# Sheaf stage of a four-layer graph network: 55 one-hot columns a chunk in place of 50, and where they run

### What is the reference?

```python
xs, xd = x[src], x[dst]                       # 16 features each
def reflection(a, b):
    h = relu(concatenate([a, b], axis=1) @ W1.T + b1)      # 32 -> 64
    return h @ W2.T + b2                                   # 64 -> 16
F_s = householder(reflection(xs, xd))         # I - 2 v v^T / |v|^2
F_d = householder(reflection(xd, xs))
L_sd = -einsum('eki,ekj->eij', F_s, F_d)
coef = deg_inv_sqrt[src] * deg_inv_sqrt[dst]
msg_s = coef[:, None] * einsum('eij,ej->ei', L_sd, xd)
msg_d = coef[:, None] * einsum('eji,ej->ei', L_sd, xs)
out = x - zeros_like(x).at[src].add(msg_s) - zeros_like(x).at[dst].add(msg_d)
return relu(out)
```

### What does the change do?

55 columns of a chunk go the one-hot way and 70 through the scatter. Five of them run in each of the eight groups, and the remaining fifteen behind the last group, while VectorE reflects. The lane values get a third buffer, indexed by the block of five within the chunk; the float values for the one-hot columns move from a buffer of their own into the unused part of the vectors' buffer. VectorE no longer waits, ahead of the reflection, until all columns of the chunk before are summed.

```diff
-MT = 50
+MT = 55
...
+    def lane_buffer(self, o, b, t):
+        return (b * (o.mt // ACCS) + t) % 2 if o.lanes == 2 else t % o.lanes
+
     def lane_values(self, v, o, k, b, t, parts):
-        n = o.mt // ACCS
-        r = (b * n + t) % 2
-        if not (first(k, 1) and t < 2):
-            v.wait_ge(o.s_tile, k * o.mt + (t - 1) * ACCS)
+        r = self.lane_buffer(o, b, t)
+        if not (first(k, 1) and t < o.lanes):
+            free = t - o.lanes + 1
+            v.wait_ge(o.s_tile, k * o.mt + (free if o.lanes == 2 else max(free, 0)) * ACCS)
...
-            tiles = [range(q * MT // SG, (q + 1) * MT // SG) for q in range(SG)]
-            opens = [[t for t in range(MT // ACCS) if t * ACCS in tiles[q]] for q in range(SG)]
+            tiles = [range(q * ACCS, (q + 1) * ACCS) for q in range(SG)]
+            late_tiles = range(SG * ACCS, MT)
+            opens = [range(q, q + 1) for q in range(SG)] + [range(SG, MT // ACCS)]
...
-            VP = sb("matmul_values", [P, MT, D])
+            VP = V[:].rearrange("p c f -> p (c f)")[:, EQC * DW:EQC * DW + MT * D].rearrange("p (c f) -> p c f", f=D)
...
                             second(3)
+                        if not first(k, 1):
+                            for i in late_tiles:
+                                self.tile_sum(pe, o, k - 1, 1 - b, i)
                         pe.wait_ge(s_val, k + 1)
...
                             if not first(k, 1) and q + 1 < SG:
                                 ahead(q + 1)
+                        if not first(k, 1):
+                            for i in late_tiles:
+                                self.onehot_act(a, o, k - 1, 1 - b, i)
...
                             if not first(k, 1):
-                                if q + 1 < SG:
-                                    ahead(q + 1)
+                                ahead(q + 1)
...
-                        if not first(k, 1):
-                            v.wait_ge(o.s_tile, k * MT)
                         w(v.tensor_scalar(n2[:], n2[:], 1e-24, None, ALU.max))
```

### What does the profiler show before the change?

One profiled execution on the slowest core, in us unless ns is written; L12 is line 12 of the kernel. 1 busy time (PEld: TensorE's weight loads), 2 busy tenths in 40 slices (PEclk: granted clock), 3 DMA queues, 4 the chain that ended last, 5 costly groups with the idle time before them and its releaser, 6 DMA issues. The chain is left out here.

```text
span 27384.3 us, 206288 instructions
## 1 busy us (share of the span) xinstructions
PE 10673.4 (39%) x61414; PEld 7318.9 (27%) x61414; DVE 9052.7 (33%) x15004; ACT 8400.1 (31%) x8986; POOL 20052.3 (73%) x17824
## 2 busy tenths in 40 slices
PE   0000000100000057777776676749998874000004
PEld 0000000100000034444444444436666653000003
DVE  2333333222222133333333333324433322333331
ACT  0000000000000035555555555638888860000001
POOL 5777776677777577777777777568888863777775
PEclk9999999555555568888888778869999987555557
DMA  2111111111111112222222222123333324666664
GB/s 79 30 30 36 30 30 31 18 27 27 27 30 27 22 29 29 29 29 29 29 29 29 32 36 30 22 49 49 51 50 50 49 24 131 204 207 203 203 207 123
DMA packets 2038400, 1639.07 MB, mean 60 GB/s; under 512 B 868362, under 2 KB 1838548, under 8 KB 2020260
## 3 DMA queue, kind: packets, MB, share of 16 engines
q0 software_dynamic: 1061008, 588.28, 15.9%
q10 hardware_dynamic: 818050, 577.62, 6.4%
q1 hardware_dynamic: 158354, 460.98, 4.9%
HBM read 938.69 MB, written 686.90 MB: 59 GB/s over the span
## 5 line engine op out<-in xcount | busy, mean ns | idle before, releaser
L1199 POOL DMA_INDIRECT acc<-column_sums,sum_rows x4000 | 6639.9, 1660 | 1441.3 <-issue 1179.9
L717 POOL DMA_INDIRECT gathered<-gat_table,src_index x6250 | 6052.3, 968 | 2053.5 <-issue 2053.5
L1141 PE MATMUL node_sums<-placed_row,lane_values 128*128 128x392 bf16 x27000 | 5155.9, 345 | 1193.0 <-ACT placed_row L1129 1079.8
L1419 POOL DMA_INDIRECT gathered<-sheaf_table,src_index x3125 | 3156.4, 1010 | 1233.5 <-issue 875.7
L2137 POOL DMA_INDIRECT gathered<-message_table,src_index x3125 | 3062.1, 980 | 984.7 <-issue 951.7
L1127 ACT ACTIVATE placed_row<-iota_rows,src_row_negative 128x1568 bf16<-128x1568 f32 x2250 | 3582.3, 1592 | 269.7 <-PE node_sums L1141 205.4
L1141 PEld LDWEIGHTS node_sums<-placed_row,lane_values 128*128 128x128 bf16 x27000 | 2620.1, 103 | 3477.1 <-ACT placed_row L1129 1558.0
L1129 ACT ACTIVATE placed_row<-placed_row 128x1568 bf16<-128x1568 bf16 x2250 | 3397.5, 1510 | 71.1
L829 PE MATMUL histogram<-high_onehot,low_onehot 128*128 128x98 bf16 x3125 | 368.4, 279 | 7793.2 <-DVE high_onehot L743 7793.2
L816 ACT ACTIVATE decays<-decays 128x375 f32<-128x375 f32 (+1 forms) x50 | 20.6, 412 | 8226.1 <-DVE weights L787 8226.1
L829 PEld LDWEIGHTS histogram<-high_onehot,low_onehot 128*128 128x128 bf16 x3125 | 235.1, 131 | 7926.3 <-DVE high_onehot L743 7926.3
(11 more groups left out here) (397 smaller groups left out, 17322.3 us busy)
## 6 DMA issues: line engine op xcount, KB each, us to landing
message_rows<-gathered ACTq DMA_DIRECT2D x250, 1600.0 KB
src_rows<-src_rows SPq DMA_DIRECT2D x225, 640.0 KB
src_rows<-src_rows SPq DMA_DIRECT2D x125, 960.0 KB
gathered<-gat_table,src_index POOLq DMA_INDIRECT x6250
gat_rows<-scanned ACTq DMA_DIRECT2D x25, 3375.0 KB
acc<-column_sums,sum_rows POOLq DMA_INDIRECT x4000, 3.1
gat_rows<-scanned ACTq DMA_DIRECT2D x25, 2125.0 KB, 6.8
start_values<-starts SPq DMA_DIRECT2D x50, 1062.5 KB, 5.0
```

The source lines that it names most:

```text
L717: g.indirect_dma_start(G[b][:, j, :], None, tab, bass.IndirectOffsetOnAxis(ap=IX[b][:, j:j + 1], axis=0)).then_inc(s_g[b], 16)
L1141: last = pe.matmul(o.acc[:, m, 0:Q8 // 4], lane, o.OW[r][:, m * (Q8 // 4):(m + 1) * (Q8 // 4)], start=first(k, 1) and i == 0 and part == 0 ...
L1199: g.indirect_dma_start(self.acc[i], bass.IndirectOffsetOnAxis(ap=o.IXS[b][:, j:j + 1], axis=0), o.SV[b][:, j, :], None, compute_op=ALU.add ...
L1419: g.indirect_dma_start(G[b][:, j, :], None, self.tab17, bass.IndirectOffsetOnAxis(ap=IX[b][:, j:j + 1], axis=0)).then_inc(s_g[b], 16)
```

### How long did it take before?

| | |
|---|---|
| time, median of 3 runs | 27402.7 us (27401.45 to 27413.41) |
| profiled execution | 27386.06 us, span 27384.3 us |
| TensorE matmul busy | 10673.4 us (39%) |
| VectorE busy | 9052.7 us (33%) |
| ScalarE busy | 8400.1 us (31%) |
| GpSimd busy | 20052.3 us (73%) |

### Did it help?

New time over old: 0.9847, so faster.

| | before | after |
|---|---|---|
| time, median | 27402.08 us (27401.3 to 27413.41, 4 runs) | 26996.21 us (26926.43 to 27011.54, 4 runs) |
| profiled execution | 27386.06 us | 26926.43 us |

The ratio is 0.9847, 95% interval 0.9835 to 0.9859: 406 us or 1.5% faster. Measured again on another occasion it was 0.9849 (0.9833 to 0.9865).

What follows compares the result with a forecast made beforehand. The serial chain bounds a chunk before the change, GpSimd after it: 517 us over 23 chunks plus 30 us less 15 us gives -532 us, 26870 us; with 20 us on top 26890 us, range 26810 to 27000 us.

Steps and rivals of the forecast that it cites:

- Ten columns fewer in the groups take 30 us off the chain: Eight groups of a chunk: at 3.03 us a column, ten of 50 columns leaving shorten the serial chain by 30 us.
- Fifteen late columns hide behind the reflection: During VectorE's reflection: 45 us of late columns beside a 42 us gap of TensorE and ScalarE add next to nothing.
- The fear that they would be added in full: Late columns not overlapping the reflection: 45 us added against 30 us removed a chunk, 27780 us; chance of slower 0.03.
- Equality sums can only get shorter: After the reflection: TensorE stays busy ahead of the 36 us of sums, which ran at clock 0.50 after idling.
- GpSimd becomes the bound: Sheaf stage: with the chain at 297 us or less, GpSimd's 304 us bounds a chunk; 22.5 us gained, not 30.
- the 10 us that the forecast took from their rows: GpSimd's scatters in a chunk: five fewer, of 1691 + 305 ns each, take 10 us off its work.
- GpSimd needs 304 us a chunk: GpSimd's gathers and scatters after the change: 314 us less 10 us for five scatters, 304 us a chunk.
- the 20 us put on top for busier neighbours: Allowance on the whole time for GpSimd running beside busier neighbours: 20 us added to 26870 us.
- The 314 us taken as GpSimd's work: GpSimd's work a chunk before the change: 164 us on 125 gathers plus 150 us on 75 scatters.
- A chunk before took 326.5 us: Sheaf stage before the change: chunk period of 326.5 us, from 957 gathers in 2500 us at 125 a chunk.
- the expected 22.5 us a chunk: Sheaf stage: gain per chunk from 326.5 us to 304 us, 517 us over 23 chunks.
- Last chunk and tail: End of the stage: the last chunk, without a gather behind it, gains about 30 us; five more columns afterwards cost 15 us.

### Why was the prediction right, and where its sum was off?

The forecast was 26890 us, within 26810 to 27000 us, and faster. The time was 26996 us, inside by 4 us. The way and the mechanism were right; that the median still fell inside the range was luck, as two terms were off in the same direction, by 35 and 74 us, and two of the kernel's executions took 27000 and 27012 us. The steps, one by one:

**The main cause.** Before the change a serial chain of eight groups, reflection, equality sums and closing steps set a period of 325.0 us, and GpSimd waited some 11 to 12 us a chunk for it. The change took ten of 50 one-hot columns out of the groups and laid fifteen beside VectorE's reflection, which shortened the chain to about 291 us. GpSimd could not follow, and its issuing of indirect DMAs became the bound at 307.2 us. So 18 us a chunk were gained, not the 34 us by which the chain got shorter. With 20 scatters a chunk left out of the changed kernel the period fell on to 290.7 us and the time to 26577 us; the same omission in the kernel before gave a ratio of 0.9997 (0.9987 to 1.0006). One tells that GpSimd binds after the change, the other that it did not before.

**Ten columns fewer in the groups take 30 us off the chain: right.** From the gathered rows' arrival to the reflection a chunk took 232.7 us before and takes 200.8 us, 31.9 us less (means over the 22 steady chunks).

**Fifteen late columns hide behind the reflection: right.** The last one's matmuls start at 14152.54 us and run 2.16 us; the equality sums start at 14154.54 us. From the end of the groups to VectorE's first comparison it takes 42.1 us before and 42.2 us after. The fear that they would be added in full, for 27780 us, found nothing in the trace.

**Equality sums can only get shorter: right, and worth little.** TensorE came to them with a granted clock of 0.98 (2.4 GHz) instead of 0.50 (1.2 GHz). But after four of 17 rounds it was back at 0.50, although matmul records cover 27.92 of the next 28.80 us. The sums took 36.45 us before and take 33.7 us, and that is hidden under GpSimd now. The gain needs the late columns to reach up to the sums: with ten late columns in place of fifteen TensorE was idle for 16 us ahead of them, and they took 36.45 us again.

**GpSimd becomes the bound: right, and the heart of the matter.** Whoever counts the 30 us off the chain alone comes to 700 us for 23 chunks; measured were 406. With 50 columns in the new order, five more scatters each chunk, the time was 27162 us and the period 317.1 us: 9.9 us for five scatters, against the 10 us that the forecast took from their rows. Of the 17.8 us that a period got shorter, the new order alone is thus worth 7.9 us, and the five columns moved off the scatter 9.9 us. By the profiled executions that is 224 and 236 us. The medians give 230 us for the order (27392 to 27162 us) and leave some 175 of the 406 us for the count.

**GpSimd needs 304 us a chunk: the term that was off.** It is 307.2 us, and that is 3.2 x 23 = 74 us of time; the 20 us put on top for busier neighbours were too few. The 314 us taken as GpSimd's work had been measured while it paused 11 to 12 us a chunk. With the same 75 scatters and no pause it is 317.1 us. The groups over the 22 steady chunks (10257.5 to 17408.3 us before, 10221.9 to 16980.0 us after) show where the 3.2 us lie:

```profile
L1199 POOL DMA_INDIRECT acc<-column_sums,sum_rows x1654 | 2794.2, 1689 | 518.2 <-issue 499.8 <-DVEq L1632 14.4 <-DMA acc<-column_sums,sum_rows 4.0
L1419 POOL DMA_INDIRECT gathered<-sheaf_table,src_index x2747 | 2778.6, 1012 | 1062.7 <-issue 759.1 <-DVEq L1632 231.2 <-DMA acc<-column_sums,sum_rows 72.3
```
```profile
L1424 POOL DMA_INDIRECT gathered<-sheaf_table,src_index x2750 | 2859.9, 1040 | 838.1 <-issue 759.5 <-DMA acc<-column_sums,sum_rows 78.6
L1203 POOL DMA_INDIRECT acc<-column_sums,sum_rows x1542 | 2594.3, 1682 | 469.9 <-issue 462.0 <-DMA acc<-column_sums,sum_rows 5.2 <-ACT products L1529 2.7
```

The mean of a gather rose from 1012 to 1040 ns, 3.5 us in 125; a scatter's fell from 1689 to 1682 ns, 0.5 us in 70; and the gap that lay inside the pause before adds 0.3 us. Together that is the 3.2 us within rounding. In the 22 chunks 41 of GpSimd's instructions ran over by more than 2 us (22 in the kernel before), all of them beside VectorE operations with two SBUF inputs: 28 beside additions in the reflection, 13 beside the scans and the first comparison. Here are two views of the changed kernel's timeline, first GpSimd, then VectorE:

```profile
14117.34 0.94 POOL L1424 DMA_INDIRECT gathered<-sheaf_table,src_index  x1 [0.30 <-issue]
14118.58 5.03 POOL L1424 DMA_INDIRECT gathered<-sheaf_table,src_index  x1 [0.30 <-issue]
14123.92 2.66 POOL L1203 DMA_INDIRECT acc<-column_sums,sum_rows  x1 [0.31 <-issue]
14126.88 1.92 POOL L1203 DMA_INDIRECT acc<-column_sums,sum_rows  x1 [0.30 <-issue]
14129.10 1.55 POOL L1203 DMA_INDIRECT acc<-column_sums,sum_rows  x1 [0.30 <-issue]
```
```profile
14114.12 4.32 DVE L1604 TENSOR_TENSOR products<-vectors,vectors_ps 128x4000 f32<-128x4000 f32 x1
14118.47 4.33 DVE L1606 TENSOR_TENSOR src_dst<-src_dst,products 128x4000 f32<-128x4000 f32 x1
14122.83 2.24 DVE L1607 TENSOR_TENSOR products<-vectors,src_dst 128x2000 f32<-128x2000 f32 x1
14125.11 2.24 DVE L1608 TENSOR_TENSOR products<-vectors,src_dst 128x2000 f32<-128x2000 f32 x1
14127.39 4.32 DVE L1609 TENSOR_REDUCE dots<-products 128x250 f32<-128x4000 f32 x1
```

The gather that meets the 4.33 us addition of two SBUF tensors takes 5.03 us in place of 0.94 us. The one before, beside an equally long product with an input in PSUM, takes 0.94 us, and a scatter beside the reduction 1.55 us. It is so in each of the 22 steady chunks. Exactly one instruction of GpSimd starts during this addition, and it ends 0.8 us behind the addition if it is a gather and 1.4 to 1.5 us behind it if it is a scatter, however early it started: 3.2 to 4.1 us over its undisturbed duration of 0.95 or 1.57 us (2.4 to 4.0 us in the kernel before). During the product with an input in PSUM, in each chunk of both kernels, two to four of them start, none of them over by more than 0.1 us. Summed over a chunk, GpSimd's instructions ran 16.6 us over their undisturbed durations before and 19.1 us after. Of the difference 1.7 us lie in the scans through the closing steps (3.3 and 5.0 us), where GpSimd now issues some 26 instructions in place of 20, as it no longer stands still there, and 1.2 us in the reflection (6.5 and 7.7 us); elsewhere it is 0.4 us less.

The Trainium skill, GPSIMD Engine Reference, Specifications, lists GpSimd's SBUF interfaces as shared with VectorE, with contention when a VectorE instruction has two SBUF inputs or runs in a 2-port performance mode. The trace agrees for two SBUF inputs (5.03 us against 0.94 us), and no run here tests the performance mode. Two runs point the same way: 9.0 us more of operations with two SBUF inputs a chunk gave 27023 us, 8.6 us more with an input in PSUM gave 26977 us. The loss is far smaller than the operations' length, 1.9 us for 9.0 us; why, no run shows.

**A chunk before took 326.5 us: slightly off.** That figure came from 957 gathers counted in 2500 us. The starts of the chunks give 325.0 us, so 1.5 x 23 = 35 us of the forecast gain were never there. With the 3.2 us the expected 22.5 us a chunk become 17.8 us, which closes that term: 22 steady chunks gave 392 us in the profiled executions, and the chunk ahead of them 25 us.

**Last chunk and tail: right.** A gain of 30 us less 15 us of extra columns was forecast; from the last chunk's start to the end of the stage 20 us were gained.

**Still open.** The profiled executions of the changed kernel, 26926 and 26924 us, are faster than all its others, 26963 to 27012 us; the profiled execution of the kernel before lies only 15 us below its others, 27401 to 27413 us. So the profiled executions gained 460 us and the medians 406 us, and the 54 us between them can't be laid on a line: no trace shows the slower executions.

### What carries over to other kernels?

When a chain is shortened, first add up what runs beside it: here its 34 us shrank to 18 us because an engine that had waited only 11 to 12 us a chunk took over. That engine's work per period, read while it still pauses, can come out too low, since its pauses may lie where its neighbours would disturb it: here 314 us were read, and the same instructions without the pause took 317.1 us. And take a period from the starts of an instruction that runs once per iteration, not from a count in a window.

### What did the runs show of the hardware?

One indirect DMA instruction of GpSimd can be held for about as long as one VectorE operation with two SBUF inputs lasts (5.03 us beside 4.33 us): in all 22 steady chunks, before and after, the one that started during it ended 0.8 us (gather) or 1.4 to 1.5 us (scatter) after it. Yet more such operations in a row cost little: four additional ones of 2.24 us took 1.9 us a chunk. TensorE's float32 equality sums ran at a granted clock of 0.50 (1.2 GHz) from end to end, in 36.45 us, where TensorE had been idle ahead of them for 46 us (kernel before), 16 us (ten late columns) or 8.5 us (one product of the reflection repeated twice more: 36.46 us). Where wide bf16 matmuls at a mean clock of 0.96 reached right up to them, the clock was 0.98 in the first 5.80 us and 0.50 in the 28.80 us that followed, though matmul records cover 27.92 us of these; the sums took 33.7 us.
